# Second attention layer: value products of four steps in one burst, exponentials and copies moved to fit

### Which function is being tuned?

```python
scores = jnp.einsum('bhqd,bhkd->bhqk', q, k) / jnp.sqrt(HD)
scores = scores + beta * adj_e
scores = jnp.where(adj_e > 0, scores, -9e15)
probs = jax.nn.softmax(scores, axis=-1)
out = jnp.einsum('bhqk,bhkd->bhqd', probs, v)
...
x = _layernorm(x + out)
```

### What was edited?

In the second layer the value products of a group run in one burst of all eight key blocks, at i % 4 = 0. ScalarE copies both halves of a transposed step only there (before: at i % 4 = 1 and i % 12 = 7), and VectorE copies the second half at the other three steps. ScalarE makes the exponentials of steps i+2 and i+3 in the burst's step, none in the next, and that of i+2 in the other two. The first layer is as it was.

```diff
-PV_PARTS = (1, 2)
+PV_PARTS = (1, 1)
...
         def acts_b(l, i):
 
-            return (i % 4 == 1 or i % 12 == 7) if l == 1 else i % 2 == 1
+            return i % 4 == 0 if l == 1 else i % 2 == 1
+
+        def exps_at(l, i):
+
+            ahead = ((2, 3), (), (2,), (2,))[i % 4] if l == 1 and i >= 0 else (2,)
+            return [i + a for a in ahead if i + a < STEPS[l]]
...
-                        s = i + 2
-                        if s < n:
+                        for s in exps_at(l, i):
                             t, h = s // HEADS[l], s % HEADS[l]
                             act.wait_ge(sum_ready, b * NSTEP + STEP0[l] + s + 1)
```

### Where does the old version spend its time?

How to read it: one execution, slowest core, us unless ns; L and a number is a source line. 1 busy time by engine, 2 the same in 40 slices (tenths; PEclk the granted TensorE clock), 3 DMA queues, 4 the chain that set the end, 5 groups by cost and what they waited for, 6 DMA issues and landing times.

```text
span 4991.8 us, 123168 instructions
## 1 busy us (share of the span) xinstructions
PE 4626.5 (93%) x44044; PEld 3942.3 (79%) x44044; DVE 3032.2 (61%) x5730; ACT 3029.6 (61%) x5863; POOL 1185.2 (24%) x1311
## 2 busy tenths in 40 slices
PE   2999999999899998998989989899898998989998
PEld 2788787878788787887878878788787887878877
DVE  2553865548665585645856458564684646846467
ACT  2662866539565395744957449574594735946368
POOL 0021420224102241023410334003330034301242
PEclk9999999999999999999999999999999999999999
DMA  8232231231402314024140241302413124142141
GB/s 281 63 117 56 64 89 47 113 80 47 105 23 113 91 38 103 27 108 96 39 102 23 108 96 42 100 22 108 103 35 104 41 85 103 35 108 87 40 107 56
DMA packets 127819, 400.03 MB, mean 80 GB/s; under 512 B 23296, under 2 KB 46464, under 8 KB 123648
## 3 DMA queue, kind: packets, MB, share of 16 engines
q1 hardware_dynamic: 108592, 340.27, 22.0%
q0 software_dynamic: 18640, 51.94, 4.6%
HBM read 236.01 MB, written 30.28 MB: 53 GB/s over the span
## 4 chain that ended last, share of the span: by engine, by line
PE 40%; issue 39%; DMA 7%; POOL 6%; SPq 6%; DVE 2%; ACT 1%; POOLq 0%; DVEq 0%; ACTq 0%
PE ps L1046 12%; PE ps L1034 7%; PE ps L1080 7%; SPq L356 5%; PE ps L949 4%; PE ps L951 4%; PE ps L950 4%; DMA arena<-stg 2%; DMA A<-in_adj 1%; DMA wv<-split_v 1%; POOL O L657 1%; POOL stat L431 1%; POOL O L673 1%; POOL X L669 1%; DMA arena<-O 1%
## 5 line engine op out<-in xcount | busy, mean ns | idle before, releaser
L902 DVE CUSTOM_DVE_ANT_0 T<-ps,A 128x1024 f32<-128x1024 f32 x1184 | 1446.7, 1223 | 726.7 <-PE ps L1020 534.6
L798 ACT ACTIVATE T<-T,nmax 128x1024 f32<-128x1024 f32 x1280 | 1488.1, 1163 | 94.3 <-DVE nmax L902 94.3
L1046 PE MATMUL ps<-ident,T 128*128 128x128 f32 x10240 | 1356.2, 277 | 1.9
L1046 PEld LDWEIGHTS ps<-ident,T 128*128 128x128 f32 x10240 | 1189.6, 143 | 211.3 <-issue 114.1
L786 ACT COPY PT<-ps 128x512 f32<-128x512 f32 x1280 | 749.1, 585 | 523.2 <-PE ps L1046 519.7
L1080 PE MATMUL ps<-PT,V 128*48 128x128 f32 (+1 forms) x20480 | 913.7, 275 | 10.5 <-DVE O L884 5.1
L1080 PEld LDWEIGHTS ps<-PT,V 128*48 128x48 f32 (+1 forms) x20480 | 752.2, 115 | 121.8 <-issue 79.5
L1034 PE MATMUL ps<-arena 96*128 96x512 f32 x1536 | 569.1, 454 | 76.1 <-DMA arena<-stg 55.1
L914 DVE COPY PT<-ps 128x512 f32<-128x512 f32 x768 | 527.2, 686 | 33.4 <-PE ps L1046 31.7
L1020 PE MATMUL ps<-arena 48*128 48x512 f32 x3072 | 448.7, 426 | 80.0 <-DMA arena<-stg 69.9
L499 DVE TENSOR_TENSOR hT<-V,hT 128x512 fp32r<-128x512 f32 x192 | 146.1, 764 | 490.5 <-ACT hT L829 490.5
(11 more groups left out here) (97 smaller groups left out, 6805.6 us busy)
## 6 DMA issues: line engine op xcount, KB each, us to landing
arena<-split_ff SPq DMA_DIRECT2D x96, 768.0 KB, 15.4
A<-in_adj SPq DMA_DIRECT2D x120, 512.0 KB, 3.5
arena<-stg SPq DMA_DIRECT2D x328, 128.0 KB, 5.8
wqk<-split_qk SPq DMA_DIRECT2D x100, 384.0 KB, 5.6
arena<-stg POOLq DMA_DIRECT2D x216, 128.0 KB, 5.6
arena<-stg SPq DMA_DIRECT2D x112, 192.0 KB, 6.0
wv<-split_v SPq DMA_DIRECT2D x17, 1152.0 KB, 9.0
arena<-stg POOLq DMA_DIRECT2D x80, 192.0 KB, 5.0
```

The costliest lines, as they stand in the source:

```text
L798: nc.scalar.activation(T[:, s % TS, :], T[:, s % TS, :], ACT.Exp, bias=nmax[:, t, h:h + 1], scale=-1.0, accum_out=rsum[:, t, h:h + 1]).the ...
L902: nc.vector.tensor_tensor_reduce(T[:, s % TS, :].rearrange("p (a n) -> p a n", a=2), ps[:, 2 * (s % 2):2 * (s % 2) + 2, :], adj_rows(l, t) ...
L1046: mm = pe.transpose(ps[:, t_bank(i, part), k * P:(k + 1) * P], T[:, i % TS, kk * P:(kk + 1) * P], ident[:])
```

### How long did it take before?

| what | value |
|---|---|
| time, median of 3 (lowest to highest) | 4986.79 us (4981.08 to 4995.9) |
| profiled execution: time, span | 4993.63 us, 4991.8 us |
| granted TensorE clock, mean | 0.975 |
| busy, share of the span | PE 93%, PEld 79%, DVE 61%, ACT 61%, POOL 24% |
| steady stretch of the second layer, 520 to 680 us | 79 steps (158 score products, two per step), 2.03 us per step, 8.10 us per four |
| the same stretch, VectorE idle before L902 | 19.7 us, of it 14.3 for PE's scores, 4.6 for one mask |
| the same stretch, VectorE's statistics of an output tile | 0.55 us (L418) and, after 0.15 us of wait, 0.18 us (L420), each 6 times |

### What was expected?

A loop through VectorE and TensorE was taken as the bound: 3.42 + 1.22 + 0.19 + 1.03 + 1.84 + 0.93 = 8.63 us for four steps; with statistics +160 us, perhaps 10 off. Likeliest 5137 us, range 5070 to 5190.

### What happened to the run time?

Run time went up by 3.1%.

| kernel | time, median (lowest to highest) | ratio to before, 95% interval |
|---|---|---|
| before, same chip | 4991.34 us (4981.08 to 4999.58) | |
| changed | 5146.17 us (5143.36 to 5153.9) | 1.0314 (1.0289 to 1.0338) |

A forecast was written before the change was run, and what follows sets the result against it.

The forecast's parts named there:

- The step from ring to time: Second layer's attention loop: the loop's length is the new period; 26.8 us for twelve steps against 24.3, 64 times, +160 us.
- this ring: Loop through VectorE and TensorE: VectorE's next addition needs the score product queued behind the burst; 8.63 us for four steps.
- Reciprocal: VectorE's reciprocal, one term of the loop's length in the second layer: 0.19 us.
- Second half of the burst: TensorE's added half of the value products, from 32.8 us of loads over 1272 times 32: 0.82 us.
- Statistics: VectorE's work on the output every twelfth step, now on the loop: about 0.9 us with aggregate and waits.
- The period before: Four steps of the second layer's attention loop before the change: 8.10 us, 24.3 for twelve.
- The stage's ends: Ends of the second layer's stage and one late mask, which hides some of the loss: perhaps 10 us off.
- TensorE's idle time before a burst: In the kernel before, TensorE loses some 0.3 us before a burst.
- What ends the burst's wait: The doubled burst waits for VectorE's copy of the step before; last copy with hand-over to the burst 1.03 us.
- The picture of the kernel before: Second layer's attention loop before: TensorE nearly full, VectorE with slack of about 1 us in four steps.
- The other forecast: TensorE stays the bound; saved switch, 0.2 + 0.17 us in each of 192 groups, gives 71 us: 4916 us; faster 0.05.
- ScalarE was dismissed: ScalarE's two exponentials in a row fit under the burst and set nothing; no time counted.

### Why was the prediction right, and where its terms were off?

**The main cause.** In the changed kernel VectorE's work and TensorE's burst of value products run one after the other in a ring. The burst needs VectorE's copy of the step before it and the scaling queued behind that copy; VectorE's next addition needs a score product that TensorE makes only behind the burst. Three additions, three copies, the reciprocal, the scaling, the burst and the score product take 8.54 us for four steps, where the kernel before took 8.00. With that one score product moved ahead of the burst, and nothing else changed, the kernel took 5022.2 us instead of 5146.2: 124 of the 155 us came back, and four steps took 7.93 us. What stayed comes from every third group of four steps, in which VectorE also makes the statistics of an output tile: 8.59 us there, 7.88 in the kernel before.

**Which part of the change made it.** The parts do not add up, since each version has another longest ring. The kernel before took 4993.0 us beside these, and 4987.6 us beside the one of 5036.9 us. With the burst merged alone, 5122.4 us: the ring then ran through ScalarE, which had two copies and two exponentials to do behind the burst, 8.74 us for four steps. With the copies moved as well, but not the exponentials, 5150.3 us: the ring through VectorE. With the exponentials moved and the copies left alone, 5036.9 us: both rings are eased, and 8.07 us are left. So the placing of the copies, which put one of 0.60 us on VectorE into the steps behind the burst, cost 109 of the 155 us once the exponentials are moved. With everything but the merged burst, 5068.6 us: undoing the merge gave back 78 of the 155 us, and the merge alone cost 129.

**The step from ring to time was right.** It was forecast that the period would be the length of this ring, 8.63 us, and the kernel 5137 us (5070 to 5190). The ring measured 8.54 us and the kernel 5146.17 us. The Trainium skill says on its page "PSUM — Partial Sum Buffer", section "Engine vs sequencer instructions", that the queues of ScalarE and VectorE are strict first in, first out. The traces agree: in the kernel with the score product ahead of the burst VectorE stood idle for 1.21 us before a copy, and the reciprocal behind that copy, whose input (the row sums of four steps whose value products were already done) had long been there, began only at 597.91 us, after it.

**Terms that were off, and cancelled.** The way the time comes about was forecast; that 5137 us came within 10 us of the measurement is in part luck, since these errors have both signs.
- Reciprocal: 0.19 us forecast, 0.09 measured. It was read where it stands behind an addition; behind a copy it takes less.
- Second half of the burst: 0.82 forecast; the whole burst took 1.88, so 0.86 beside the first half's 1.02.
- Statistics: 0.9 us forecast, 0.99 measured (9.53 against 8.54). In the kernel before the third group, which has them, took only 7.88 us: there ScalarE took over a second copy more, at i % 12 = 7, which the change gave to VectorE.
- The period before: 8.10 us, taken from 79 steps in 160 us, held a one-time wait of 4.6 us for a mask. The steady twelve steps took 23.9 us, not 24.3. The steady loss is thus 26.6 - 23.9 = 2.7 us for twelve steps, where 2.5 was forecast; times 64 that is 173 us.
- The stage's ends: 10 us taken off, with the mask hiding a part. Against those 173 us the measured 155 leave some 18 us: in the loops themselves 149 us were lost and not 173, and outside them 6 more. Which of the loops' first and last steps give the difference was not read. The mask hid nothing: its wait was 4.6 us before and 4.4 us after in the same stretch.
- TensorE's idle time before a burst: some 0.3 us in the forecast; the trace has 8.4 us before some 40 half bursts, 0.2 us each. It did not enter the sum.

**What ends the burst's wait was named too loosely.** The forecast had the copy alone. Between the copy (590.90 us) and the burst (591.93 us) VectorE also scales the result of the group before (591.50, 0.28 us long), and the profile puts TensorE's last wait down to that scaling: 138.1 us in the whole kernel, 5.1 before. The sum did not suffer, since the 1.03 us were read from start to start and held the scaling. The traces put the start on the scaling: the burst began 0.15 us after the scaling's end (591.78) and 0.34 after the copy's (591.59). With the second copies back in their old places the group with the statistics has ScalarE's copy ahead of the burst and none of VectorE's, and the burst still began 0.14 us after the scaling's end (594.16 and 594.30). A kernel whose burst does not wait for the scaling was not run.

**The picture of the kernel before was nearly right.** It was said that TensorE is nearly full there and that VectorE's slack is free. It too has a ring, of 8.00 us: two half bursts, an addition, a copy and a scaling on VectorE between them, and two score products with their transposes. But that ring is only 0.11 us longer than TensorE's own work (half bursts 4.11 us apart, and 4.00 where nothing holds TensorE up), so TensorE was the bound to within that. The other forecast, 4916 us, expected one of two bursts' switches to be saved, 0.2 + 0.17 us. That gain could not show, because the merge took VectorE's and ScalarE's work out of TensorE's shadow; with the score product ahead of the burst, groups without statistics took 7.93 us against 8.01, a gain of 0.08.

**ScalarE was dismissed too quickly.** In the changed kernel its two exponentials in a row set nothing: with the exponentials back in their old places it took 5150.3 us, the same as the 5146.2 of the change. But with the copies and exponentials moved and two half bursts kept, they delay a copy of the next step and transposes wait 0.30 us. That is some 36 of the 76 us which this kernel lost (5068.6 us, 4993.0 for the kernel before); some 31 more come from the group in which VectorE took over a copy (estimates from the distances of its half bursts; no run separates the two). And with the merged burst, but the copies and exponentials in their old places, ScalarE is the engine that sets the time.

### What carries over to other kernels?

Before work is merged into one long burst on an in-order engine, list what other engines wait for that stands behind it in the queue, and what the burst itself waits for. If both run over the same engine, the burst's whole length adds to the work of that engine that lies between them, although neither engine is full: here VectorE was 59% busy and TensorE 90%. Issue the next product ahead of the burst where its buffers are already free, and follow every engine's way once around, since easing one ring only uncovers the next.

### What did the runs show of the hardware?

VectorE's reciprocal of 128 x 4 numbers took 0.09 us of its engine's time, from its start to the next, behind a copy out of PSUM (587.95 to 588.04 us in the changed kernel). Behind an addition that writes its row maximum at the end it took 0.20 us (598.26 to 598.46 with the second copies in their old places). The profile gives it 0.17 us in both. It also has the reading of the row maximum, 0.08 us long, start at the same moment as the reciprocal; whether that reading is the difference was not tried. Lengths in a row of the timeline overlap: a copy of 0.69 us was followed by the next operation after 0.60. For a sum, the distance between starts in the same order of operations is the figure to take.
